# Two-branch cross-attention on one core: the image branch's last steps, the query reads and parts of the preparation change places

## The diff under test

- `tail_c` (sums, reciprocal, mask and product of the image softmax) of tile n-1 leaves slot 4 of tile n and stands in slot 0 of tile n+1, between the low parts of the queries and the dots. The last tile keeps it where it was.
- What hangs on it moves along: `pip_high` on ScalarE from slot 0 to 1, `pip_low` on GpSimd and the transpose on the DMA queue from slot 1 to 2, the first `image_product` on TensorE from slot 2 to 3, the two halves of `add_residual` from slots 2 and 3 to 3 and 4.
- `stack_queries`, the four reads of q_back, goes from slot 2 to slot 1 of the DMA queue.
- In the preparation x is loaded ahead of W_k, its rows are squared and scaled before the first reductions across partitions (into buffers that are free by then), and W_k is measured before the factors of the context are linked.
- The tables of batch 1 (`rest_values(1)`, and the norm columns, now `norm_tables(1)`) are filled in the loop's first tile instead of the preparation; TensorE waits for them at the first tile of batch 1.

```diff
@@ -163,7 +163,6 @@
         x_hat = part(P, C)
         x_junk = part(P, C)
         q_hl = part(P, 2, CC * P, dt=F16)
-        x_spare = area[:, cut[0]:cut[0] + C]
         q_stack = part(P, 2, HG, NG * P, dt=F16)
         assert cut[0] <= cut_inputs
         e = part(P, NG, HG, T)
@@ -303,7 +302,7 @@
             eng.wait_ge(job_act, by_act(len(jobs) - 1))
             eng.wait_ge(job_dve, by_dve(len(jobs) - 1))
             eng.wait_ge(wsplit_lo, 2)
-            eng.wait_ge(tables_ready, 3)
+            eng.wait_ge(tables_ready, 2)
             eng.wait_ge(k_stacked, 16 * 4 * HG)
             eng.wait_ge(ip_stacked, 2)
 
@@ -337,10 +336,14 @@
             for half in range(2):
                 eng.wait_ge(y_ready[half], count)
 
+        early_rows = wv_hl[:].rearrange("p a b c -> p (a b c)").bitcast(F32).rearrange("p (n c) -> p n c", n=2)
+        early_junk = wo_hl[:].rearrange("p a k c -> p (a k c)").bitcast(F32)[:, 0:2 * C].rearrange(
+            "p (n c) -> p n c", n=2)
+
         def unit_row(n):
 
 
-            return x_junk if known(n) and n == 1 else x_hat
+            return early_rows[:, n] if before(n, 2) else x_hat
 
         def loads_ahead(n):
 
@@ -354,14 +357,14 @@
             for b in range(B):
                 sp.dma_start(ctx_main[:, b, :], ctx[b, TR:T, :]).then_inc(ld_ctx, 16)
                 sp.dma_start(ctx_rest[b * 32:b * 32 + 32, :], ctx[b, 0:32, :]).then_inc(ld_ctx, 16)
+            def load_x(n, u):
+                sp.dma_start(x_in[:, u, :], x_t[n]).then_inc(ld_x[u], 16)
+
+            load_x(0, 0)
+            load_x(1, 1)
             w_k_chunks = w_k.rearrange("(c p) n -> p c n", p=P)
             sp.dma_start(w_stage[:, 0, 0:EC // 2], w_k_chunks[:, 0:EC // 2]).then_inc(ld_k_head, 16)
             sp.dma_start(w_stage[:, 0, EC // 2:EC], w_k_chunks[:, EC // 2:EC]).then_inc(ld_k, 16)
-            def load_x(n, u):
-                sp.dma_start(x_in[:, u, :], x_t[n]).then_inc(ld_x[u], 16)
-
-            load_x(0, 0)
-            load_x(1, 1)
             sp.dma_start(w_stage[:, 1], w_v.rearrange("(c p) n -> p c n", p=P)).then_inc(ld_v, 16)
             sp.dma_start(wq_sb, w_q.rearrange("(c p) n -> p c n", p=P)).then_inc(ld_q, 16)
             sp.dma_start(wo_sb, w_out.rearrange("(c p) n -> p c n", p=P)).then_inc(ld_out, 16)
@@ -464,9 +467,9 @@
                     queries_next = not before(n, 1) and not (known(n) and n + 1 >= NT)
                     if g == 0 and queries_next:
                         write_queries(n + 1, 1 - u)
-                    if g == 1 and not before(n, 2):
+                    if g == 2 and not before(n, 2):
                         transpose_pip(n - 2)
-                    if g == 2 and queries_next:
+                    if g == 1 and queries_next:
                         stack_queries(n + 1, 1 - u)
                     if g == 3 and loads_ahead(n):
                         transpose_x(n + 2)
@@ -534,12 +537,11 @@
                 nc.gpsimd.partition_all_reduce(N(m), N(M0 + m), P, bass.bass_isa.ReduceOp.max
                                                ).then_inc(all_max, 1)
 
+            unit_rows(0, 0)
+            unit_rows(1, 1)
             across(0, N_CTX)
             across(1, N_WK)
             nc.gpsimd.memset(t_rest[:], 0.0).then_inc(zeroed, 1)
-            inputs_read(pool)
-            unit_rows(0, 0)
-            unit_rows(1, 1)
             across(2, N_WV)
             nc.gpsimd.memset(vip_blk, 0.0).then_inc(zeroed, 1)
             for hl in range(2):
@@ -702,7 +704,7 @@
                 act.wait_ge(ld_x[u], (n - u + 2) * 8)
                 if not before(n, 2):
                     act.wait_ge(xsq_guard, n)
-                nc.scalar.activation(x_spare if before(n, 2) and n else x_junk, x_in[:, u, :], ACT.Square, scale=X_UP ** -1, accum_out=x_sq[:, u:u + 1]
+                nc.scalar.activation(early_junk[:, n] if before(n, 2) else x_junk, x_in[:, u, :], ACT.Square, scale=X_UP ** -1, accum_out=x_sq[:, u:u + 1]
                                      ).then_inc(xsq_ready, 1)
 
             def x_high(n):
@@ -723,28 +725,30 @@
                 act.wait_ge(fac_ready, factors)
                 copy(dst, src, F(f)).then_inc(wsplit_hi, 1)
 
-            def rest_values(b):
+            def rest_values(b, quarters):
 
                 for hl in range(2):
                     for h in range(2):
                         r = slice(64 * h + 32 * b, 64 * h + 32 * b + TR)
                         vr = v_rest[r, hl, :].rearrange("p (n h d) -> p n h d", h=2, d=D)
-                        for q in range(4):
+                        for q in quarters:
                             rows = slice(32 * q, 32 * q + TR)
                             pairs = slice(h * NPR // 2, (h + 1) * NPR // 2)
                             last = copy(t_rest[rows, hl, b, pairs, q % 2, 0:D], vr[:, :, q % 2, :])
                 return last
 
+            for n in range(2):
+                row_squares(n, n)
             for k in range(len(jobs)):
                 kind, who = jobs[k][0], jobs[k][3]
+                if k == job_at("v")[3]:
+                    act.wait_ge(xsq_ready, 2)
                 if k == job_at("v")[1]:
                     split_weight(ld_q, wq_hl[:, HI], wq_sb, 3, WQF)
                 if k == job_at("v")[3]:
                     split_weight(ld_out, wo_hl[:, HI], wo_sb, 4, WOF)
-                if k == job_at("kT")[0]:
+                if k == job_at("v")[0]:
                     inputs_read(act)
-                    for n in range(2):
-                        row_squares(n, n)
                 if k == job_at("v")[0]:
                     x_high(0)
                 if k == job_at("v_rest")[0]:
@@ -752,9 +756,7 @@
                 if k == job_at("kip")[0]:
                     act.wait_ge(zeroed, 1)
                     emptied(act, job_at("v_rest")[0])
-                    rest_values(0).then_inc(tables_ready, 1)
-                if k == job_at("wv")[0]:
-                    rest_values(1).then_inc(tables_ready, 1)
+                    rest_values(0, range(4)).then_inc(tables_ready, 1)
                 if k in BESIDE:
                     n = BESIDE[k]
                     q_high(n, n, 0)
@@ -846,12 +848,14 @@
                         exps(i + 1, 1 - par, (g + 1) % NG, u if g < NG - 1 else 1 - u,
                              (n + 1, 1 - u) if beside else None)
                         rest_high(i + 1, 1 - par, (g + 1) % NG)
-                    if g == 0 and not before(n, 2):
+                    if g == 1 and not before(n, 2):
                         pip_high(n - 2)
                     if not (known(i) and i < 1):
                         copy_stats(i - 1, (g - 1) % NG, u if g >= 1 else 1 - u)
                     if g == 3 and not before(n, 1):
                         text_high(n - 1)
+                    if before(n, 1) and g < 4:
+                        rest_values(1, (g,)).then_inc(tables_ready, 1)
                     if g == 0 and loads_ahead(n):
                         row_squares(n + 2, u)
                     if g == 1 and loads_ahead(n):
@@ -915,6 +919,9 @@
 
             def factors(kind):
                 if kind == "kT":
+                    dve.wait_ge(ld_k_head, 16)
+                    dve.wait_ge(ld_k, 16)
+                    largest(N(M0 + N_WK), w_stage[:, 0].rearrange("p a n -> p (a n)")).then_inc(part_max, 1)
                     magnitude(N_CTX, 0, None, R_CTX)
                     link(ts(F(AF), F(R_CTX), 2.0 ** 9))
                     link(ts(F(GF), F(R_CTX), F(R_CTX)))
@@ -922,9 +929,7 @@
                     link(ts(F(GSC), F(GSC), 1e-37 * P_UP, op0=ALU.max))
                     link(ts(F(G2F), F(GF), 2.0 ** 5))
                     link(ts(F(GF), F(GF), 2.0 ** 4))
-                    dve.wait_ge(ld_k_head, 16)
-                    dve.wait_ge(ld_k, 16)
-                    magnitude(N_WK, 1, w_stage[:, 0], R_WK)
+                    magnitude(N_WK, 1, None, R_WK)
                     link(ts(F(KF), F(R_WK), F(R_CTX)))
                     ts(F(KF), F(KF), SCALE * 2.0 ** 4).then_inc(fac_ready, 1)
                 elif kind == "v":
@@ -962,6 +967,18 @@
                     link(ts(F(YM), F(SCR1), N(N_WO)))
                     ts(F(WVF), F(SCR0), F(R_WO)).then_inc(fac_ready, 1)
 
+            def norm_tables(b):
+
+                for hl in range(2):
+                    last = nc.vector.tensor_copy(t_main[:, hl, b, :, D:W],
+                                                 repeated(g_nat[:, hl, b:b + 1, 0:W - D], 1, HEADS))
+                    for q in range(4):
+                        rows, r = slice(32 * q, 32 * q + TR), slice(32 * b, 32 * b + TR)
+                        last = nc.vector.tensor_copy(
+                            t_rest[rows, hl, b, :, q % 2, D:WR],
+                            repeated(g_rest[r, hl:hl + 1, 0:WR - D], 1, NPR))
+                return last
+
             def row_factors(n, u):
 
                 dve.wait_ge(xrn_ready, n + 1)
@@ -1009,16 +1026,7 @@
```

(35 more changed lines are left out.)

## The computation

```python
q = heads(hidden_states @ W_q)
k_t, v_t = heads(text_ehs @ W_k), heads(text_ehs @ W_v)
probs_t = softmax(einsum('bhsd,bhtd->bhst', q, k_t) * attn_scale)
text_out = einsum('bhst,bhtd->bhsd', probs_t, v_t)
k_ip, v_ip = heads(ip_ehs @ W_k_ip), heads(ip_ehs @ W_v_ip)
attn_scores = einsum('bhsd,bhnd->bhsn', q, k_ip) * attn_scale
qsem = l2norm(einsum('bhst,bte->bhse', probs_t, text_ehs))
sem = einsum('bhse,bne->bhsn', qsem, l2norm(ip_ehs))
probs_ip = softmax(attn_scores + 0.5 * sem) * spatial_mask[None, None, :, None]
ip_out = einsum('bhsn,bhnd->bhsd', probs_ip, v_ip)
out = (text_out + ip_out) @ W_out + b_out + residual
```

## Where the time went without the edit

| | |
|---|---|
| median of 3 runs | 820.44 us (818.01 to 822.92) |
| profiled execution | 820.88 us, its span 819.1 us |
| PE, PEld, DVE busy | 86%, 73%, 80% |
| ACT, POOL busy | 71%, 55% |
| granted TensorE clock, mean | 0.971 |
| chain that ended last | PE 34%, DVE 16%, issue 11%, ACT 10%, DMA 6%, POOL 4%, SPq 4% |

### Its profile

One profiled execution on the slowest core, in us unless ns is written; L12 is line 12 of the kernel. 1 busy time (PEld: TensorE's weight loads), 2 busy tenths in 40 slices (PEclk: granted clock), 3 DMA queues, 4 the chain that ended last, 5 costly groups with the idle time before them and its releaser, 6 DMA issues.

```text
span 819.1 us, 24498 instructions
## 1 busy us (share of the span) xinstructions
PE 706.3 (86%) x7773; PEld 596.0 (73%) x7773; DVE 658.5 (80%) x2522; ACT 584.2 (71%) x1657; POOL 448.5 (55%) x506
## 2 busy tenths in 40 slices
PE   4995857788989899999899988998989998989785
PEld 3663737677878787878788877777878787878663
DVE  5555866788888888888888888888888888888872
ACT  1123747778878787888788887877878787878750
POOL 1310002666566666666666666666666666666553
PEclk9997879999999999999999999999999999999988
DMA  8565233565555665656566766655565665655421
GB/s 316 214 192 157 66 100 83 114 135 122 143 134 142 143 145 140 145 140 146 138 151 148 145 143 136 154 143 144 147 147 147 144 147 144 147 134 134 111 68 52
DMA packets 187938, 114.78 MB, mean 140 GB/s; under 512 B 149016, under 2 KB 165416, under 8 KB 187888
## 3 DMA queue, kind: packets, MB, share of 16 engines
q1 hardware_dynamic: 187888, 114.15, 56.5%
HBM read 57.38 MB, written 20.97 MB: 96 GB/s over the span
## 4 chain that ended last, share of the span: by engine, by line
PE 34%; DVE 16%; issue 11%; ACT 10%; DMA 6%; POOL 4%; SPq 4%; DVEq 1%; ACTq 0%; POOLq 0%
PE ps L1307 10%; PE ps L1334 9%; DVE area L1056 5%; ACT area L698 5%; ACT area L809 5%; PE ps L1352 4%; DMA area<-q_back 4%; PE ps L1295 4%; PE ps L1283 3%; DVE area L1036 3%; SPq L422 2%; PE ps L1343 2%; PE ps L1319 2%; SPq L411 2%; DMA xT<-x_hl 2%
## 5 line engine op out<-in xcount | busy, mean ns | idle before, releaser
L809 ACT ACTIVATE area<-ps,area,row_c 128x150 f32<-128x150 f32 x640 | 256.7, 487 | 1.2
L698 ACT ACTIVATE area<-ps 128x512 f16<-128x512 f32 (+4 forms) x400 | 171.3, 431 | 97.9 <-PE ps L1352 27.1
L1334 PE MATMUL ps<-t_main,area 128*128 128x187 f16 x1920 | 186.8, 246 | 6.4 <-ACT area L698 4.4
L593 POOL TENSOR_TENSOR area<-area 128x128 f16<-128x128 f32 x160 | 67.8, 424 | 226.0 <-ACT area L698 218.7
L1334 PEld LDWEIGHTS ps<-t_main,area 128*128 128x128 f16 x1920 | 160.2, 98 | 22.1 <-issue 16.2
L1056 DVE CUSTOM_DVE_ANT_0 area<-ps,area 128x150 f32<-128x150 f32 x640 | 161.2, 308 | 16.2 <-PE ps L1343 15.8
L1307 PE MATMUL ps<-wo_hl,area 128*128 128x320 f16 x960 | 154.5, 304 | 16.1 <-DVE area L877 8.3
L1283 PE MATMUL ps<-xT,wq_hl 128*128 128x128 f16 x2400 | 150.4, 224 | 14.8 <-DMA xT<-x_hl 14.8
L1036 DVE TENSOR_REDUCE area<-ps 128x4 f32<-128x600 f32 x160 | 124.6, 779 | 44.8 <-PE ps L1295 38.2
L1283 PEld LDWEIGHTS ps<-xT,wq_hl 128*128 128x128 f16 x2400 | 143.9, 100 | 16.3 <-issue 12.3
L1047 DVE TENSOR_TENSOR area<-ps,area 128x512 f16<-128x512 f32 x160 | 109.9, 687 | 26.2 <-ACT area L698 25.1
(11 more groups left out here) (105 smaller groups left out, 825.1 us busy)
## 6 DMA issues: line engine op xcount, KB each, us to landing
area<-q_back SPq DMA_DIRECT2D x128, 160.0 KB, 3.2
x_in<-in_x SPq DMA_DIRECT2D x32, 320.0 KB, 3.2
q_back<-area SPq DMA_DIRECT2D x32, 320.0 KB, 2.2
area<-in_x SPq DMA_DIRECT2D x32, 320.0 KB, 3.1
out<-area SPq DMA_DIRECT2D x32, 320.0 KB, 2.3
area<-area SPq DMA_TRANSPOSE x224, 2.3
area<-in_L_xattn_W_k SPq DMA_DIRECT2D x2, 1280.0 KB, 10.2
area<-in_L_xattn_W_v SPq DMA_DIRECT2D x1, 2560.0 KB, 17.7
```

The source lines that it names most:

```text
L698: return nc.scalar.activation(o, i, ACT.Copy, scale=scale)
L809: last = nc.scalar.activation(e[:, g, j, :], src, ACT.Exp, bias=s_bias[:, par, j // 2, j % 2:j % 2 + 1], scale=row_c[:, u:u + 1])
L1334: nc.tensor.matmul(ps[:, BANK_N + pr, hh * W:(hh + 1) * W], eT[:, par, e_part, j * P:(j + 1) * P], t_main[:, t_part, b, g * HG + j, :], st ...
```

## Timing with the edit

The edit cost 5.2% of the run time.

The changed kernel takes 862.75 us, the kernel before 820.38 us in the same runs: a ratio of 1.0517 (95% interval 1.0477 to 1.0557). The profiled execution's span grew from 819.1 to 862.0 us.

A forecast was written before the change was run, and what follows sets the result against it. After preparation, 32 tiles of about 21 us were to be paced by TensorE, VectorE and ScalarE in turn. Terms -16 (reads), +12 (residual), 0 (sums) and -3 (preparation) gave -7, so 813 us, range 798 to 828.

The forecast's parts named there:

- The residual, taken as +12 us: Fifth slot: query products wait about 1.0 us for the residual sum's second half; 0.4 us counted in 30 tiles, +12 us.
- My rival of the full 1.0 us in each tile: Query wait hardly binding, residual's delay counting fully in every tile: 842 us, half of it 827; slower had chance 0.24.
- The sums, taken as 0: Image softmax's sums move behind the next maxima, ahead of the dots; VectorE has as much to do before those: 0.
- The query reads, taken as -16 us: TensorE waits 27.0 us over the loop for stacked queries; reads one slot earlier land in time, 16 us counted: -16.
- The preparation, taken as -5 and +2: Before the loop: less GpSimd idle time and shorter TensorE wait, -5; copies return +2 in the first tile: -3.

## Afterwards

### Why the prediction was wrong

I forecast 813 us, range 798 to 828: -16 us for the earlier query reads, +12 us for the residual's later second half, -3 us in the preparation, nothing for the sums' new place. The kernel took 862.75 us against 820.38.

**The main cause** is the second half of the residual sum. When the first image product moved to the fourth slot, the change put this half into the fifth, behind a subtraction that ends about 0.5 us after TensorE could start the 60 query products, and these may not overwrite their PSUM banks before the half has been read. TensorE waits 1.03 us there in nearly every tile; the start of the queries, counted from the slot's own product, goes from 1.20 to 2.39 us. With both halves put into the fourth slot and nothing else touched, the changed kernel took 827.81 us: 34.9 of the 42.4 us gone. In the kernel before, the late half alone cost 22.4 us (842.63).

**The residual, taken as +12 us.** I saw this wait, and its length of 1.0 us was right. The step that failed is its weight: "TensorE's idle time behind them absorbs part; in some tiles a stall of VectorE does", so that 0.4 us per tile would count. Some 1.2 us per tile did, 34.9 us in all. What absorbs it belongs to the old kernel's timing. There a VectorE subtraction behind the queries takes 1.57 instead of 0.24 us in every other tile of the steady stretches; TensorE then waits 0.82 and 0.43 us for what follows, and the tile takes 21.6 instead of 20.7 us. The late half alone, in the old kernel, left these tiles at 21.6 us and took the others from 20.7 to 22.0 us. In the changed kernel with both halves in the fourth slot, that subtraction is short in 31 of 32 tiles, and nothing is left to absorb the delay: the late half took all steady tiles from 21.4 and 21.5 to 22.6 and 22.7 us. I had set the delay against a stall that the rest of the change removes. It is not the sums' leaving alone that removes it: with the sums in their old slot as well, the late half cost 42.1 us (851.45 against 809.34), more and not less. The stall stands in all three kernels that keep the image products in the third and fourth slots and the residual's halves there (820.38, 815.49 and 816.23 us) and in neither of the two that have them all in the fourth; no run moves one step of that group alone into the fourth, so which one removes it stays open. My rival of the full 1.0 us in each tile, 842 us, was nearer and still 21 us short.

**The sums, taken as 0.** I argued that VectorE has the same work ahead of the dots in either order. That is true of the work and not of the time. The sums need nothing from the next scores, so ahead of the maxima they run while TensorE makes the queries for 3.5 us and VectorE would stand idle: with both residual halves in the fourth slot and the sums moved, VectorE has 0.93 us of such idle time. Behind the maxima they lie in the chain from scores to dots to the copied results to the next product. With both halves in the fourth slot, the sums ahead of the maxima gave 809.34 us, behind them 827.81 us: 18.5 us, where I had 0. With the late half in place, putting the sums back gave only 11.3 us, since each of the two losses hides part of the other; both together came to 53.4 us. And with the image products and the residual back in their old slots the sums' place hardly matters: that kernel took 816.23 us with the sums moved and the new preparation, the kernel before with the earlier reads alone 815.49 us. There the tiles with the short subtraction are 0.2 us longer with the sums moved and those with the long one 0.3 us shorter. So the 18.5 us are the price in this schedule, not the price of the move as such.

**The image products, not in my sum.** With both in the fourth slot, TensorE's product with the tables starts 2.15 us after the slot's scores instead of 1.66 us, while the third slot, rid of one of them, needs 0.2 to 0.3 us less. Putting the whole image chain back gave 11.6 us beyond the residual's part as long as the sums stood in their new slot. With the sums in the old slot no such loss shows: both image products in the fourth slot, the earlier reads and the new preparation gave 809.34 us, below the 815.49 us of the earlier reads alone. Tiles with the short subtraction grew there from 20.7 to 21.0 us, but the others, rid of the long one, fell from 21.6 to 20.5 us.

**The query reads, taken as -16 us.** The mechanism was right and the size was not: -4.8 us (815.49) for the earlier reads alone in the old kernel. TensorE's waits for the reads, 27.0 us, disappeared, and 18.8 us of waits for ScalarE came up in their place. The wait had stood beside another that ends later: from the fourth slot's product to the fifth's it is 2.89 us with the wait for the reads (before) and 2.90 us without (after), since the fifth needs the copied results of the fourth. I had set aside 11 of the 27 us for this; 22 would have been right.

**The preparation, taken as -5 and +2.** Right in this pair of traces: the first scores start at 107.46 instead of 113.17 us, and the third tile's queries at 131.43 instead of 134.59 us, so 5.7 us won and 2.5 us given back in the first tile, where the table copies now stand between ScalarE's steps. No run has the preparation alone, and the traces scatter: the three with the old one have these queries at 134.0 to 135.1 us, the five with the new one at 131.4 to 134.7 us, a mean gain of about 1.3 us. Either way it is small beside 42 us.

**TensorE's clock** adds a little. In three tiles of the changed kernel's trace the 60 products take 5.15 us instead of 3.52, 1.63 us each and 5 us in all; the trace of before has two early tiles with 4.08 and 4.54 us, so the difference is some 3 us. In one of them the windows show it (columns: us, PE, PEld, DVE, ACT, POOL busy, granted clock, DMA share, GB/s):

```profile
357.00:358.00 1.00, 0.43 (x5) 0.43 (x6) 1.00 (x8) 0.97 (x4) 0.43 (x1) 0.83 0.00 0
358.00:359.00 1.00, 1.00 (x13) 1.00 (x11) 0.93 (x7) 0.41 (x2) 0.80 (x2) 0.50 0.61 230
359.00:360.00 1.00, 1.00 (x12) 1.00 (x11) 0.96 (x2) 0.00 (x0) 1.00 (x1) 0.50 0.93 179
360.00:361.00 1.00, 1.00 (x12) 1.00 (x10) 0.69 (x4) 0.27 (x1) 0.19 (x1) 0.50 1.06 341
361.00:362.00 1.00, 1.00 (x20) 1.00 (x18) 0.00 (x0) 0.00 (x0) 0.00 (x0) 0.96 1.26 281
```

The granted clock fell to 0.50 (1.2 of 2.4 GHz) for some 3 us right behind two waits, of 0.83 and 1.03 us. In most other tiles the products took 3.52 us behind the same 1.03 us wait, so such waits did not always cost the clock.

### What to carry to other kernels

Before work is moved between slots, follow what is chained to it down to the last reader of a shared buffer: here moving a step of the image softmax brought the last reader of two PSUM banks right ahead of TensorE's longest run, though that reader could have stayed a slot earlier. Work that depends on nothing new is better placed in front of the step that waits than behind it: once the residual was out of the way, the same 1.1 us of sums held the maxima up by 0.2 or 0.6 us there, and one step later cost 18.5 us over the 32 tiles. When several parts move together, take each one's slack from the schedule that the others leave, not from the trace of before: the stall that would have hidden the residual's delay was itself a loss, and the rest of the change removed it.

### What the runs showed of the hardware

A small VectorE operation can take six times its length beside a GpSimd operation, by a matter of 0.1 us. The difference of two SBUF tensors, 128x80 float32 (L1096), and GpSimd's bias sum (L586) in the kernel before, in two tiles in a row:

```profile
352.06 1.57 DVE L1096 TENSOR_TENSOR area<-area 128x80 f32<-128x80 f32 x1
373.53 0.24 DVE L1096 TENSOR_TENSOR area<-area 128x80 f32<-128x80 f32 x1
```

```profile
352.00 1.54 POOL L586 TENSOR_TENSOR area<-area,bias_sb 128x640 f32<-128x640 f32 x1
373.64 1.55 POOL L586 TENSOR_TENSOR area<-area,bias_sb 128x640 f32<-128x640 f32 x1
```

Started 0.06 us behind GpSimd's operation it ends with it; started 0.11 us ahead it takes 0.24 us. The kernel before has the long form in 10 of 32 tiles, every other one of its steady stretches: these take 21.6 us and their neighbours 20.7 us. The changed kernel has it at 1.20 us in 30 tiles, started 0.44 us behind GpSimd's operation; it costs nothing there, since VectorE still waits 0.66 us for the next scores. The changed kernel with both residual halves in the fourth slot and the sums in the fifth (809.34 us) has the short form (0.24 to 0.27 us) in 31 tiles. The Trainium skill, SBUF — State Buffer, section "SBUF: two separate sides", says that the port pair of VectorE and GpSimd is an exclusive lock held for a whole instruction and won by whoever starts first, also for VectorE operations with two SBUF inputs. The traces agree on VectorE's side; on GpSimd's they show no clear block, as its sum takes 1.53 to 1.63 us in every tile looked at, whichever of the two starts first.

GpSimd's reductions across partitions started late when elementwise GpSimd work stood in front of them. In the preparation before, the first one behind the row scaling started at 47.99 us after 6.07 us of idle time that no event explains, though its input was ready by 42.33 us. With the scaling moved ahead of all reductions, this gap stands once, early, and the same reduction follows its input at once:

```profile
21.85 0.38 POOL L537 PARTITION_ALL_REDUCE mx<-mx  x1 [6.87 <-issue]
...
41.80 0.35 POOL L537 PARTITION_ALL_REDUCE mx<-mx  x1 [13.14 <-DVE mx L893]
```

The Trainium skill, GPSIMD Engine Reference, section "2.1 Instruction dispatch", gives about 6 us for the first call to a freshly loaded kernel, with no instruction in the profile to show for it; the size agrees, but no run here shows that code was loaded, and in the kernel before two such reductions had already run (14.48 and 25.82 us) when the gap came, so it was not the first call of that operation.
